# Routing steps, scatters and a bias addition one or two slots later in a fused attention and mixture-of-experts kernel

### What is the reference?

```
x = x + attention(layernorm(x), ctx)          # 16 heads of 8, causal
h = layernorm(x)
scores = sigmoid(h @ gate_w + bias)           # 8 experts
top_scores, top_idx = top_k(scores, 2)        # the routing
top_scores = top_scores / (sum(top_scores) + 1e-6)
combined = sum over the 2 experts of 0.1 * top_score * (gelu(h @ up_w + up_b) @ down_w + down_b)
shared = 0.1 * (gelu(h @ sw_up + sb_up) @ sw_down + sb_down)
out = shared + combined
x = x + out / (max(abs(out)) + 1e-6)
```

### What does the change do?

Only sort keys change. The bias addition `xb` moves one slot later for the groups after the first. For the first five portions the key of the first routing step moves 7 us later, the second 14 us, the third 13.2 us, `rank` 0.6 us, `place` 7.2 us and the scatters 7 us (`times` holds them in the order er, route 0, route 1, rank, place, route 2, first scatter, step between scatters). No instruction is added or removed.

```diff
@@ stage_order()
-        at(o - 6 + .45 if n else -1.6, "xb", n)
+        at(o - 5 + .45 if n else -1.6, "xb", n)
...
     for p, (a, z) in enumerate(PORTIONS):
         s = 7.0 * (4 * z + 10) - end
-        times = LATE_PORTION.get(p, (s + .8, s + 4.8, s + 11.8, s + 32.6, s + 32.8, s + 25.8, s + 38.9, 7.0))
+        times = LATE_PORTION.get(p, (s + .8, s + 11.8, s + 25.8, s + 33.2, s + 40.0, s + 39.0, s + 45.9, 7.0))
```

### What does the profiler show before the change?

How to read it: one execution, slowest core, us unless ns; L and a number is a source line. 1 busy time by engine, 2 the same in 40 slices (tenths; PEclk the granted TensorE clock), 3 DMA queues, 4 the chain that set the end, 5 groups by cost and what they waited for, 6 DMA issues and landing times.

```text
span 849.9 us, 21662 instructions
## 1 busy us (share of the span) xinstructions
PE 753.1 (89%) x6977; PEld 509.6 (60%) x6977; DVE 648.7 (76%) x1774; ACT 637.8 (75%) x1185; POOL 539.4 (63%) x634
## 2 busy tenths in 40 slices
PE   5899899988998898888977869999999999978994
PEld 2345455544554554444545648788888888877773
DVE  5767778788778886886746786877778777767897
ACT  3488888877877787777579958888888888869630
POOL 6476765879777887777567774156666665654540
PEclk9999999999999999999899989999999999999997
DMA  4552643441212221221001243667767788782973
GB/s 127 175 177 76 192 137 113 149 146 58 82 59 71 61 86 58 74 68 58 27 17 43 65 160 126 242 237 251 261 244 240 275 294 283 265 278 93 280 228 100
DMA packets 100934, 126.97 MB, mean 149 GB/s; under 512 B 20919, under 2 KB 82039, under 8 KB 94807
## 3 DMA queue, kind: packets, MB, share of 16 engines
q1 hardware_dynamic: 92183, 107.08, 39.7%
q0 software_dynamic: 8640, 18.50, 6.2%
HBM read 77.84 MB, written 39.64 MB: 138 GB/s over the span
## 4 chain that ended last, share of the span: by engine, by line
PE 55%; DVE 13%; POOL 10%; ACT 10%; issue 9%; SPq 1%; DMA 1%; DVEq 0%; ACTq 0%; POOLq 0%
PE bank L1373 5%; PE bank L1448 4%; PE bank L1459 4%; PE bank L1461 4%; PE bank L1449 4%; PE bank L1450 4%; PE bank L1460 4%; PE bank L1385 4%; POOL xs_scratch L1227 4%; ACT prob L781 4%; POOL prob L1212 3%; PE bank L1353 3%; PE bank L1369 2%; PE bank L1328 2%; DVE nm L853 2%
## 5 line engine op out<-in xcount | busy, mean ns | idle before, releaser
L781 ACT ACTIVATE prob<-bank,padb,sc 120x512 f32<-120x512 f32 x256 | 178.4, 777 | 71.2 <-PE bank L1373 71.1
L1234 POOL DMA_INDIRECT y_scratch<-yo,ti x142 | 141.2, 994 | 122.1 <-DVE yo L1135 89.9
L1212 POOL TENSOR_SCALAR_AFFINE_SELECT prob<-prob 120x512 f32<-120x512 f32 x256 | 160.2, 636 | 83.5 <-ACT prob L781 78.4
L853 DVE TENSOR_REDUCE nm<-bank 128x4 f32<-128x480 f32 x256 | 150.3, 649 | 55.8 <-PE bank L1353 55.8
L1112 DVE TENSOR_TENSOR gl<-gf,gh 128x512 fp32r<-128x512 f32 (+1 forms) x220 | 144.4, 660 | 47.2 <-ACT gh L829 46.9
L1227 POOL DMA_INDIRECT xs_scratch<-x2r,idx x128 | 129.1, 1009 | 33.4 <-issue 32.6
L829 ACT ACTIVATE gh<-gf 128x512 fp32r<-128x512 f32 (+1 forms) x220 | 132.8, 604 | 5.1
L823 ACT ACTIVATE gf<-bank,wt 128x512 f32<-128x512 f32 (+1 forms) x156 | 99.9, 641 | 5.8 <-DVE gl L1112 5.6
L1373 PE MATMUL bank<-qblk,kT 32*120 32x512 f32 x512 | 74.8, 630 | 0.0
L1353 PE MATMUL bank<-kblk,qT 32*128 32x480 f32 x512 | 72.8, 640 | 1.3 <-DMA kblk<-kT 1.2
L1385 PE MATMUL bank<-prob,vm 120*32 120x128 f32 x2048 | 70.4, 279 | 2.8 <-ACT vm L750 1.7
(11 more groups left out here) (202 smaller groups left out, 1655.7 us busy)
## 6 DMA issues: line engine op xcount, KB each, us to landing
wt<-w_scratch SPq DMA_DIRECT2D x39, 1032.0 KB, 5.1
xt<-xs_scratch SPq DMA_DIRECT2D x32, 280.0 KB, 4.7
w_scratch<-x2t SPq DMA_DIRECT2D x8, 1024.0 KB, 5.3
wt<-y_scratch SPq DMA_DIRECT2D x28, 256.0 KB, 4.7
xs_scratch<-padc SPq DMA_DIRECT2D x15, 280.0 KB, 3.1
x<-in_x SPq DMA_DIRECT2D x16, 256.0 KB, 3.1
qblk<-qT SPq DMA_DIRECT2D x64, 64.0 KB
x_scratch<-x SPq DMA_DIRECT2D x16, 256.0 KB, 2.4
```

The costliest lines, as they stand in the source:

```text
L781: e.activation(prob[u % NP][0:LK, :], banks[bi][0:LK, :], ACT.Exp, scale=sc[0:LK, 0:1], bias=padb[0:LK, t:t + 1]).then_inc(a_ex, 1)
L853: e.tensor_reduce(nm[:, g, i // 2, :], bk[:, 0:480].rearrange("p (j k) -> p j k", j=4), AX.X, ALU.max, negate=True).then_inc(v_mx, 1)
L1212: e.affine_select(out=pv, in_=pv, compare_op=ALU.is_ge, fill=0.0, base=0, pattern=[[0, 4], [1, 128]], channel_multiplier=-1).then_inc(p_cu ...
L1234: e.indirect_dma_start(y_dram, bass.IndirectOffsetOnAxis(ap=ti_[r % NWS][:, c:c + 1], axis=0), yo_[r % NYO][:, c, :], None).then_inc(d_y[r ...
```

### What were the times without the change?

| what | value |
|---|---|
| median of 3 runs | 849.84 us (848.35 to 850.37) |
| profiled execution | 851.64 us, its span 849.9 us |
| PE busy | 753.1 us (89%) |
| DVE busy | 648.7 us (76%) |
| ACT busy | 637.8 us (75%) |
| POOL busy | 539.4 us (63%) |
| chain that ended last | PE 55%, DVE 13%, POOL 10%, ACT 10%, issue 9% |

### What happened to the run time?

The kernel now needs 3.5% more time.

The changed kernel takes 881.93 us (median of 10 runs, 877.61 to 887.5) against 851.87 us before (10 runs, 848.35 to 858.6): a ratio of 1.0346, 95% interval 1.0311 to 1.038. It is 30 us slower. The forecast was 845 us, with 838 to 853 as its range. Now and then an execution falls in a slower state of the chip; every ratio here compares the other, fast runs only, so that it can differ in its last digits from the quotient of the two medians beside it.

The account below looks back on a forecast made before the run. The prediction took TensorE's gaps in the attention stage, chiefly its wait for `nm` before transposing the maxima, as the bound. 12 us gain less 6 us cost, less about 1 us taken back by TensorE's work, gave 845 us, between 838 and 853.

Parts of the forecast that it names:

- the new bound would still be TensorE's wait for the transpose of the maxima: Attention stage, 100 to 440 us: TensorE waits 15.7 us for VectorE's `nm` in 10 cases; gains and losses placed there.
- moving the bias addition would bring GpSimd's power for the second norm up to 1.3 us earlier: GpSimd's slot ahead of `nb` and `nm`: power up to 1.3 us earlier; gain put at 1.2 us in about ten groups, 12 us.
- the addition would be free in its new place: GpSimd, one slot later: the 1.30 us addition would fall where GpSimd idles 4.32 us.
- taking the placing and the first routing step out of the loaded slot: VectorE would lose about 1.3 us of placing from this slot and, every second group, about 2.4 us of first routing step.
- the third step and the placing, now ahead of `nmT`: VectorE, between `nm` and `nmT` every second group: about 3.5 us of work, about 1.5 us of it uncovered by idle time.
- the rank's bank held for a slot: Two kinds of work would share the one bank left; 0.5 to 1 us allowed for it.
- the sum: 12 us gain less 6 us cost: 6 us gained, less about 1 us that TensorE's own work takes back.
- The named way to the slower side: `nmT` and maxima held up, score banks free late: costs 11 us and more, GpSimd's relief only 6; 855 us. Slower: 0.18.

### Why was the prediction wrong?

**That the new bound would still be TensorE's wait for the transpose of the maxima: right.** The forecast put gains and losses there. The wait went from 11.9 to 32.5 us in the eight groups that hold 26.5 of the 30.9 us.

**That moving the bias addition would bring GpSimd's power for the second norm up to 1.3 us earlier, a gain of 1.2 us in each of ten groups: wrong, and this is the step that failed.** The forecast took the 1.30 us of the addition out of GpSimd's queue as if the queue then closed up. It does not: the masks that followed the addition wait for ScalarE's exponential, and GpSimd stood for 1.09 us in the addition's place. The addition had been free there. The power started 5.04 us after the first mask with the change and 4.91 us before. The term was also too large for its own rows: of the ten waits between 100 and 440 us (15.7 us in all) four were of 0.3 to 0.6 us, so that a gain of up to 1.2 us in each could not come to more than about 8.9 us.

**That the addition would be free in its new place, since GpSimd stood for 4.32 us in that slot: wrong, and the main cause of the outcome.** The 4.32 us were not at that place. They lay between the slot's scatters and the masks of the next slot (269.14 to 273.46 us). The addition's new key, .45, comes ahead of the slot's own masks, .50, and so directly behind the power (263.23 to 264.28 us), where GpSimd had no pause before the change, as its timeline ahead of the transpose at 266.88 us shows:

```profile
264.25 2.40 POOL L1212 TENSOR_SCALAR_AFFINE_SELECT prob<-prob 120x512 f32<-120x512 f32 x4
...
268.18 0.96 POOL L1227 DMA_INDIRECT xs_scratch<-x2r,idx  x1 [0.30 <-issue]
```

In three of the four groups between (those without a placing), GpSimd did have a pause behind the power, of 0.8 to 2.2 us; but `nb`, VectorE's small operation on that power (128x4 numbers), ran in it. VectorE takes `nb` just ahead of `nm`, for which the transpose of the maxima waits. With the change the addition runs directly behind the power, just as VectorE starts `nb`, and the masks follow it without a gap. `nb` went from a median of 0.57 us to 2.38 us (2.42 us in the groups with a placing, 2.99 us in those without), `nm` and the transpose followed late, and TensorE stood for 3.5 to 4.4 us in each of the eight groups. With the addition moved alone the kernel took 873.0 us against 853.3, +2.35% of the +3.46%; with the rest of the change alone it took 856.1 us, the same as before within the measurement. With the addition moved in the same slot to behind the four masks, the whole change took 862.6 us. In the kernel before, with only the addition moved, to just ahead of the power, the time was 875.5 us against 850.6: there it delays the power, and `nb` then meets the masks. In both places the addition stands on the way from GpSimd's scatters through the power to `nb`, and that is where it costs.

That `nb` stretches beside GpSimd's work is shown by its length: 0.15 to 0.16 us where GpSimd stands, 1.18, 1.77 and 2.36 us beside two, three and four masks, 2.42 to 3.1 us beside the addition and masks. The Trainium skill, page "SBUF — State Buffer", section "Who interferes with whom", says that a VectorE instruction with two SBUF inputs contends with a GpSimd instruction that reads SBUF, because they share a read interface. `nb` has two such inputs, and by that rule the trace agrees. The same section says, in its line on VectorE's two-port modes, that whoever issues first gets the shared pair for the whole instruction. Here `nb` stood through the addition and two, three or four masks in succession, so more than one instruction went ahead of it. No run changed `nb`'s inputs, so that the port is the reason is argued, and that GpSimd's neighbouring work is the condition is what the runs show.

**That taking the placing and the first routing step out of the loaded slot would help by up to 1.3 and 2.4 us: seen for the placing only with the addition left in its old place, and the reverse of it for the routing step.** VectorE came to `nb` earlier, and stood there: in the groups that had lost the routing step it waited 1.14 us for the power and then lasted 2.99 us (1.77 us with the addition in its old place). The routing step's delay had been of use. In the group at 240 us before the change it held up the maxima and with them the exponential, which began at 238.20 us; GpSimd stood for 1.70 us behind the power, and `nb` took 0.15 us in that pause. With the routing part alone changed, the exponential of the same group began at 236.37 us, before the power; the masks followed the power at once, and the transpose waited 2.81 us where it had not waited at all. In the other groups, where the placing had moved from ahead of `nb` to behind `nm`, the transpose waited 1.2 us instead of 2.3. The time of the whole stayed the same within the measurement.

**That the third step and the placing, now ahead of `nmT`, and the rank's bank held for a slot would cost at most 2.3 us in five portions, 6 us counted: right in kind beside the moved addition, but by another path.** With the addition moved, the late placing costs about 9 us (873.0 us with the placing put back). With the addition in its old place it costs nothing that can be told: 856.1 us with the placing late, 860.0 us with it early. The steps themselves take 2.1 us (281.39 to 283.48), not 3.5. The forecast named the bank's hold for other work only; that the transpose of the maxima itself takes the rank's bank was missed. Where `nb` is short, the transpose waits 1.2 us for the placing; the two other kinds of work that share the bank left wait 0.86 and 0.69 us.

**A price that the sum did not have: the clock.** TensorE's idle time grew by 19.2 us in the eight groups, its busy time for the same 2605 matmuls by 7.4 us, with a granted clock of 0.89 instead of 0.96. After a stop of 3.53 us the granted clock read 0.50, that is 1.2 GHz, and eight score matmuls took 1.93 us instead of 1.03. Before the change, a stop of 0.32 us was followed by a clock of 1.00, one of 2.33 us by 0.50 and another of 2.34 us by 1.00; with the change each of the eight groups has a stop of 3.5 us or more. So the added idle time brought over a third of its own length in added busy time.

**The named way to the slower side** was late `nmT` and maxima, with 855 us. The direction was there, the cause was another and the loss, 30 us, some six times the 5 us named.

What stays open: whether the routing part alone is slower with the placing early (860.0 us, ratio 1.0112) than with it late (856.1 us, ratio 1.0031). The traces have `nb` at 1.18 us against 0.16 us in the groups with a placing, but the intervals overlap. The scatters' own shift was not tried alone.

### What carries over to other kernels?

Work that stands ahead of a wait for another engine can be free: taking it away then makes the engine wait longer and brings nothing forward. A pause in a trace belongs to one place in the queue; look which instructions stand on either side of it, and whether the moved work really lands between them. Before moving work into another engine's idle time, look at which short operation of a neighbour runs in that pause and whether TensorE waits for it. On one queue, a few hundredths of a slot (ahead of four masks or behind them) decided 20 us.

### What did the hardware show that was not expected?

One `scalar_tensor_tensor` on 128x4 numbers took 0.15 us beside an idle GpSimd and up to 3.1 us beside a bias addition and four masks that followed one another without a pause. It ended with the second, third or fourth mask, not with the instruction that was running when it started. Once, with the addition behind the masks, it took 3.60 us beside four masks and the addition after them. And TensorE's stop of 3.53 us was followed by 4.6 us of work at a granted clock of 0.50, which at the full clock would take about half of that (an estimate from the eight score matmuls, 1.93 us against 1.03).
